# Opening the mixture's first units inside cross attention's last batch, and choosing experts behind the second chunk

**Trace summary.** How to read it: one execution, slowest core, us unless ns; L and a number is a source line. 1 busy time by engine, 2 the same in 40 slices (tenths; PEclk the granted TensorE clock), 3 DMA queues, 4 the chain that set the end, 5 groups by cost and what they waited for, 6 DMA issues and landing times. The chain is left out here.

```text
span 3199.8 us, 54077 instructions
## 1 busy us (share of the span) xinstructions
PE 3020.5 (94%) x19362; PEld 2114.6 (66%) x19362; DVE 2136.0 (67%) x4977; ACT 1626.0 (51%) x2781; POOL 737.4 (23%) x852
## 2 busy tenths in 40 slices
PE   4899999999999988999999977999999999999999
PEld 3566666656666654444444426888999999888887
DVE  4777777777777775788888835444666666555543
ACT  2455555555555554466666643334666666433332
POOL 2222222222222221344444321540000000111100
PEclk8899999999999998899999988999999999999999
DMA  4344444544455334577777626973666666766532
GB/s 117 82 92 96 96 102 103 108 91 96 97 106 111 69 79 121 154 214 217 219 208 220 175 96 239 318 268 125 243 247 243 237 239 237 280 223 223 196 126 78
DMA packets 283686, 527.16 MB, mean 165 GB/s; under 512 B 35086, under 2 KB 158734, under 8 KB 278302
## 3 DMA queue, kind: packets, MB, share of 16 engines
q1 hardware_dynamic: 259246, 377.01, 42.6%
q0 software_dynamic: 24176, 146.69, 13.0%
HBM read 294.82 MB, written 130.55 MB: 133 GB/s over the span
## 5 line engine op out<-in xcount | busy, mean ns | idle before, releaser
L556 ACT ACTIVATE d_probs<-d_e 128x512 f32<-128x512 f32 x768 | 417.3, 596 | 419.6 <-PE d_e L845 277.4
L2117 DVE TENSOR_TENSOR f_w_lo<-f_raw,f_w_hi 128x1536 fp32r<-128x1536 f32 (+1 forms) x205 | 349.9, 1707 | 268.9 <-ACT f_w_hi L2063 268.8
L690 DVE CUSTOM_DVE_ANT_0 d_m<-d_m,d_mask_w 128x256 f32<-128x256 f32 x1024 | 402.5, 454 | 72.2 <-PE d_m L868 70.7
L1306 ACT ACTIVATE c_probs<-d_e 128x512 f32<-128x512 f32 x512 | 281.6, 608 | 206.5 <-PE d_e L1495 206.1
L1395 DVE TENSOR_REDUCE c_mx<-d_m 128x1 f32<-128x512 f32 x512 | 320.5, 674 | 80.1 <-PE d_m L1485 79.8
L2310 PE MATMUL f_bank<-f_xh,f_w_hi 128*128 128x512 f32 (+2 forms) x1640 | 341.5, 330 | 22.5 <-DVE f_w_lo L2117 20.0
L2063 ACT CAST f_w_hi<-f_raw 128x1536 fp32r<-128x1536 f32 (+1 forms) x205 | 295.5, 1441 | 122.8 <-PE f_bank L2328 113.2
L2310 PE MATMUL f_bank<-f_xh,f_w_lo 128*128 128x512 f32 (+2 forms) x1640 | 338.7, 329 | 0.0
L2310 PE MATMUL f_bank<-f_xl,f_w_hi 128*128 128x512 f32 (+2 forms) x1640 | 338.0, 328 | 0.0
L2310 PEld LDWEIGHTS f_bank<-f_xh,f_w_hi 128*128 128x128 f32 (+1 forms) x1640 | 263.1, 184 | 56.7 <-issue 22.9
L2310 PEld LDWEIGHTS f_bank<-f_xh,f_w_lo 128*128 128x128 f32 (+1 forms) x1640 | 259.0, 185 | 27.7
(11 more groups left out here) (198 smaller groups left out, 5143.1 us busy)
## 6 DMA issues: line engine op xcount, KB each, us to landing
f_raw<-weights_in SPq DMA_DIRECT2D x88, 768.0 KB, 5.1
d_q_st<-d_q_tr SPq DMA_DIRECT2D x128, 256.0 KB, 5.4
x_sorted_scratch<-d_mask_w SPq DMA_DIRECT2D x78, 256.0 KB, 4.4
f_rows_in<-x_sorted_scratch SPq DMA_DIRECT2D x78, 256.0 KB, 3.0
y_sorted_scratch<-f_acc SPq DMA_DIRECT2D x78, 256.0 KB, 2.5
d_x_sb<-x_in SPq DMA_DIRECT2D x64, 256.0 KB, 4.4
d_q_st<-d_q_tr SPq DMA_DIRECT2D x128, 128.0 KB, 5.1
c_k_st<-c_kh SPq DMA_DIRECT2D x128, 128.0 KB, 3.2
```

What stands on the lines that cost most here:

```text
L556: a.activation(probs[:, g % PSLOTS, gi, :], e_ps[e % 2][:], ACT.Exp, scale=HD ** -0.5).then_inc(e_free[e % 2], 1)
L690: ins = v.tensor_tensor_reduce(half, half, mask_w[:], 1.0, LOWEST, ALU.add, ALU.max, mx[:, h % 2, br, first + a, t:t + 1])
L1306: a.activation(probs[g % PSLOTS][:, j, :], e_ps[e % 2][:], ACT.Exp, scale=XROWS ** -0.5).then_inc(e_free[e % 2], 1)
L2117: v.tensor_tensor(w_of(w_lo, u), raw_of(u), w_of(w_hi, u).bitcast(F32), ALU.subtract).then_inc(w_lo_done, 1)
```

**Starting point.**

- time, median of 3 (lowest to highest): 3198.44 us (3196.68 to 3204.59)
- profiled execution: its time, its span: 3201.6 us, 3199.8 us
- TensorE busy: 3020.5 us, 94%
- VectorE busy: 2136.0 us, 67%
- ScalarE busy: 1626.0 us, 51%
- mean granted TensorE clock: 0.973
- chain that ended last: TensorE 39% of the span, nearly all of it lines 2310 (gate, up) and 2328 (down)

**Task.**

```python
x = x + attn(layernorm(x), wq, wk, wv, wo, lambdas)        # 32 heads, differential, causal
x = x + xattn(layernorm(x), ctx, ctx)                      # softmax over channels, 8 groups of 32 rows
x = x + ffn(layernorm(x), ...)

# ffn
probs = softmax(x @ gate_w.T);  top_w, top_i = top_k(probs, 2)
h = silu(x @ w_gate[e]) * (x @ w_up[e]);  expert_out[e] = h @ w_down[e]      # 8 experts of 352
sh = silu(x @ sw_gate) * (x @ sw_up)                                          # shared, 1408
out = sum_e combine[e] * expert_out[e] + (sh @ sw_down) * sigmoid(x @ shared_gate_w)
```

**Patch.** The mixture gets fixed places in the memory that cross attention has stopped using and takes over the attention stages' PSUM banks. Each of its engine programs is split into `opening(b, q)`, called behind every step of cross attention, and `main()`, the second block. B is 16, so (B - 1, q) is the last batch and (B, q) the steps behind it. The openings hold the first two units' weights and rows, `gate_up` of units 0 and 1, `down` of unit 0, and the third unit's cast; the loads of the third to fifth unit's weights are issued there too. In `main()` the choice of the experts moves from the front to behind the second unit, and `weigh`, the counts, ranks and places come one unit later than before. In cross attention, each pair of score products changes order.

```diff
         def step(b, q):                                    # cross attention, TensorE
             for j in range(4):
+                if g is not None:
+                    score_by_key(g, j)
                 if scores:
                     score_by_query(*scores[j])
-                if g is not None:
-                    score_by_key(g, j)
...
                 later(at, q)
+                opening(at, q)
...
+        def opening(b, q):                                 # SyncE
+            if (b, q) == (B - 1, 1):
+                sp.wait_ge(tail.st_used, B + 2)
+                sp.wait_ge(tail.xt_stored, 65)
+                for u in shared[:2]:
+                    load_weights(u)
+                load_x(0)
+            if (b, q) == (B, 0):
+                sp.wait_ge(tail.v_used, B + 3)
+                load_weights(shared[2])
+            if (b, q) == (B, 2):
+                for u in shared[RAW:RAW + 2]:
+                    load_weights(u)
...
-            load_x(0)
-            for u in shared[:RAW]:
-                load_weights(u)
...
+        def opening(b, q):                                 # ScalarE
+            if (b, q) == (B - 1, 2):
+                act.wait_ge(tail.st_used, B + 2)
+                weights_hi(units[0])
+            if (b, q) == (B - 1, 3):
+                weights_hi(units[1])
+            if (b, q) == (B, 2):
+                open_up(units[0])
+            if (b, q) == (B, 4):
+                act.wait_ge(tail.t_full, tail.place["context", B - 1, 1][1] + 1)
+                act.wait_ge(tail.lo_ready, 2 * B + 1)
+                hidden_hi(units[0])
+            if (b, q) == (B, 5):
+                weights_hi(units[2])
...
+                if q == 2:
+                    act.wait_ge(chosen, 2)
+                    a.activation(flat(ex[:]), flat(dz[:]), ACT.Exp).then_inc(ex_ready, 1)
...
+        def opening(b, q):                                 # VectorE
+            if (b, q) == (B - 1, 2):
+                dve.wait_ge(tail.v_used, B + 2)
+                dve.wait_ge(tail.st_used, B + 2)
+                weights_lo(units[0])
+            if (b, q) == (B - 1, 3):
+                weights_lo(units[1])
+            if (b, q) == (B, 4):
+                hidden(units[0])
+            if (b, q) == (B, 5):
+                hidden_lo(units[0])
+            if (b, q) == (B, 6):
+                weights_lo(units[2])
...
-            choose()
-            find_members()
-            weigh()
-            for u in units[:FED]:
-                weights_lo(u)
...
-                if q == 2:
+                if q == 1:
+                    choose()
+                    find_members()
+                if q == 3:
+                    weigh()
                     running_counts()
-                if q == 3:
+                if q == 4:
                     ranks()
-                if q == 4:
+                if q == 5:
                     places()
...
+        def opening(b, q):                                 # TensorE
+            if (b, q) == (B, 1):
+                for s in range(2):
+                    pe.wait_ge(tail.m_free[s], used(s) + 1)
+                gate_up(units[0])
+            if (b, q) == (B, 3):
+                gate_up(units[1])
+            if (b, q) == (B, 7):
+                pe.wait_ge(tail.sums_out, B * NT * 2)
+                down(units[0])
...
-            pe.wait_ge(consts, 64)
-            for u in units[:AHEAD]:
-                gate_up(u)
-            count_members()
             for u in units:
                 if q + AHEAD < Q:
                     gate_up(units[q + AHEAD])
-                down(u)
+                if q:
+                    down(u)
+                if q == 2:
+                    pe.wait_ge(consts, 64)
+                    count_members()
```

More of the change, by code:

```diff
@@ L1693, in both, with _ @@
                 later(at, q)
+                opening(at, q)
             finish()
             finish_later()
[L1697 to L1717, removed]
+        with nc.Block() as block:
+            @block.sync
+            def _(sp):
+                both(first.sync, second.sync, third.sync, sp)
+            @block.gpsimd
+            def _(pool):
+                both(first.gpsimd, second.gpsimd, third.gpsimd, pool)
+            @block.scalar
+            def _(act):
+                both(first.scalar, second.scalar, third.scalar, act)
+            @block.vector
+            def _(dve):
+                both(first.vector, second.vector, third.vector, dve)
+            @block.tensor
+            def _(pe):
+                both(first.tensor, second.tensor, third.tensor, pe)
+        with nc.Block() as block:
+            @block.sync
+            def _(sp):
+                third.sync(sp)[1]()
+            @block.gpsimd
+            def _(pool):
+                third.gpsimd(pool)[1]()
+            @block.scalar
+            def _(act):
+                third.scalar(act)[1]()
+            @block.vector
+            def _(dve):
+                third.vector(dve)[1]()
+            @block.tensor
+            def _(pe):
+                third.tensor(pe)[1]()
 class Unit:
@@ L1747, in need, with mlp @@
         eng.wait_ge(semaphore, count)
-def mlp(nc, x2, x3, xt, logits, rank_in, weights, w_exp, x_sorted, y_sorted, ident, causal, prepared, out):
+def mlp(nc, ctx, memory, seam, tail, x2, x3, xt, logits, rank_in, weights, w_exp, x_sorted, y_sorted, ident, causal, prepared, out):
     CHUNKS = SI // P
@@ new lines, in mlp, with sb, sem @@
+    small = [memory["SMALL"]]
+    def sb(n, s, d):
+        if n in memory:
+            return nc.alloc_sbuf_tensor_at("f_" + n, s, d, offset=memory[n])
+        at = small[0]
+        small[0] += -(-math.prod(s[1:]) * (2 if d == BF16 else 4) // 32) * 32
+        return nc.alloc_sbuf_tensor_at("f_" + n, s, d, offset=at)
+    def sem(n):
+        return ctx.enter_context(nc.semaphore("f_" + n))
+    idf = sb("idf", [P, P], F32)
+    xh = [sb(f"xh{i}", [P, DC, TB], F32R) for i in range(2)]
+    xl = [sb(f"xl{i}", [P, DC, TB], F32R) for i in range(2)]
@@ new lines, in mlp @@
+    raw = sb("raw", [P, 2 * RAW_AT], F32)
+    w_hi = [sb(f"w_hi{i}", [P, SECTION], F32R) for i in range(WSLOTS)]
+    w_lo = [sb(f"w_lo{i}", [P, SECTION], F32R) for i in range(WSLOTS)]
+    act_g = [sb(f"act_g{i}", [P, TB], F32) for i in range(HSLOTS)]
+    h = [sb(f"h{i}", [P, TB], F32) for i in range(HSLOTS)]
+    h_hi = [sb(f"h_hi{i}", [P, TB], F32R) for i in range(HSLOTS)]
+    h_lo = [sb(f"h_lo{i}", [P, TB], F32R) for i in range(HSLOTS)]
+    acc = sb("acc", [P, 3, TT, D], F32)
+    rows_in = sb("rows_in", [P, 4, D], F32)
@@ new lines, in mlp @@
+    gt = sb("gt", [P, NTILES, GW], F32)
+    rank_sb = sb("rank_sb", [P, NT * E], F32)
+    tri_raw = sb("tri_raw", [P, P], F32)
+    tri = sb("tri", [P, P], BF16)
+    ones = sb("ones", [P, P], BF16)
+    member = sb("member", [P, NTILES, E], BF16)
+    run = [sb(f"run{i}", [P, 16 + NTILES, E], F32) for i in range(2)]
+    rank = sb("rank", [P, NTILES, E], F32)
+    steps256 = sb("steps256", [P, 16], F32)
+    more = sb("more", [P, E, 16], F32)
+    ends = [sb(f"ends{i}", [P, 4 + E], F32) for i in range(4)]
@@ new lines, in mlp @@
+    lt = early[:, 0:NTILES * 32].rearrange("p (i g) -> p i g", g=32)
+    lg = early[:, NTILES * 32:NTILES * 48].rearrange("p (i g) -> p i g", g=16)
+    eq = early[:, NTILES * 48:NTILES * 56].rearrange("p (i g) -> p i g", g=E)
+    rest = early[:, NTILES * 56:NTILES * 64].rearrange("p (i g) -> p i g", g=E)
+    bank = [*seam.m_ps, seam.t_ps[0], *seam.e_ps, seam.o_ps, seam.t_ps[1]]
+    consts, fills = sem("consts"), sem("fills")
+    x_loaded, acc_loaded = [sem(f"x_loaded{i}") for i in range(2)], [sem(f"acc_loaded{i}") for i in range(3)]
@@ new lines, in mlp, with raw_of @@
+    ys_out, ye_out = sem("ys_out"), sem("ye_out")
+    stored, y_stored = sem("stored"), sem("y_stored")
+    route, counted, member_ready, pos_ready, w_row_ready = (
+        sem("route"), sem("counted"), sem("member_ready"), sem("pos_ready"), sem("w_row_ready"))
+    chosen, ex_ready, gt_ready = sem("chosen"), sem("ex_ready"), sem("gt_ready")
+    scattered = [sem(f"scattered{i}") for i in range(4)]
+    added, fin_step = sem("added"), sem("fin_step")
+    def raw_of(u):
+        if u.kind == "S":
+            at = RAW_AT + SECTION * (u.ordinal % RAW)
+        else:
+            at = RAW_AT * (u.n % 2) + SECTION * u.k
+        return raw[:, at:at + 2 * DC * u.width + D]
@@ new lines, in w_of, with x_free, gate_free, outputs @@
+    def w_of(part, u):
+        return part[u.q % WSLOTS][:, 0:2 * DC * u.width + D]
+    def x_free(at):
+        if at < 2:
+            return 0
+        return last_of[items[at - 2]] + 1
+    def gate_free(u):
+        if u.kind == "S":
+            return u.q
+        return u.q - 1 if u.q - 2 >= E0 else u.q
+    def outputs(u):
+        if u.kind == "S":
+            return bank[0][:], bank[1][:]
+        gu = bank[u.q % 2]
+        return gu[0:u.width, 0:TE], gu[0:u.width, TE:2 * TE]
+    def y_of(kind, n, t):
```

(188 more changed lines are left out.)

534 lines of the change are left out of this document (170 added, 364 removed).

**Predicted.** The prediction took TensorE to be bound at the seam by waits on other engines and loads. A 32.5 us lead, less about 5 us stall and about 2 us extras, left about 25 us: 3174 us, 3165 to 3187 in 8 of 10 cases.

**Outcome.** New time over old: 0.9939, so faster.

The changed kernel takes 3183.38 us (median of 5, 3175.30 to 3185.32) against 3202.59 us for the kernel before (median of 5, 3196.68 to 3204.59): 0.9939 times the time, 95% interval 0.9922 to 0.9956, or 19.2 us less. The profiled execution's span is 3181.6 us against 3199.8 us, 18.2 us less. Mean granted clock 0.977 against 0.973.

A forecast was written before the change was run, and what follows sets the result against it.

The forecast's parts named there:

- the seam bounds the kernel: Between attention block and mixture, TensorE waits on other engines and loads: busy 5.24 us in the last 20 us, then idle 19.96 us.
- its gain reaches the end: Behind the seam the chain of waits is TensorE alone, so what the seam gains should reach the kernel's end.
- the experts' rows: Scattering rows by expert starts earlier by as much as the units do, so the experts should not wait for it.
- The third unit's start near 1923 us: Third unit's gate and up start near 1923 instead of 1952.81, one down product already done: 32.5 us ahead.
- the growth of the attention block's tail by 1 to 2 us: In the attention block's tail, casts and a down product between its transposes lengthen its own chain by 1 to 2 us.
- What was to be lost behind that: Behind the third unit's start, about 5 us of stall and about 2 us of other costs, leaving about 25 us.
- a stall behind the choice of the experts: VectorE's 6.5 us choice now precedes the third unit's hidden product, for which the fourth unit's up waits: about 5 us.
- casts, tables and counts: Two extra casts in the last batch, the activation table and the counts: about 2 us lost.
- work put into TensorE's idle stretch: In the last batch, gate and up of two units (about 5.5 us each) and one down (2.72 us) fill TensorE's idle stretch.
- the swap of the two score products: In cross attention, the distance between two key products stays as it was; about nothing expected.
- the rival: In cross attention, the swap costs or gives 0.25 us in each of some 128 steps: 32 us off in either direction.

**Why the prediction was right in direction and range, and its gain a quarter too large.**

The forecast was 3174 us, 24.4 us under the 3198.44 us of the kernel before, in a range from 3165 to 3187 us; the change measured 3183.38 us, 19.2 us under the kernel before (0.9939, interval 0.9922 to 0.9956), whose median had risen to 3202.59 us with two further runs. Of the 9.4 us between forecast and measured time, 5.2 us are gain that did not come and 4.2 us are that shift.

**The main cause.** In the kernel before, the mixture's first casts stood behind the choice of the experts on ScalarE and VectorE and behind a burst of loads; TensorE idled 19.96 us for them, and its third unit started at 1952.81 us. The change loads, casts and subtracts the first weights inside cross attention's last batch, and does not put the choice ahead of unit work again. The third unit starts at 1922.74 us, and 18.2 us of that lead are left when TensorE reaches its steady pace, after which it sets the time to the end (its one longer wait there, 1.5 us, is in both kernels).

By parts, counted in the traces from the last score products of cross attention to the end (1309.0 us before, 1290.9 us in the change): the early loads with all else as before take off 4.4 us, since the first cast then still waits for the choice; the early casts (and two more early loads) another 5.5 us, since TensorE can start at once but its first activation waits behind the choice's exponential; the choice and its exponential behind the first units another 6.8 us; the early products on top of that 1.4 us. Each part rests on one trace of each kernel; in the kernel before and in the one with only the score products swapped, which do the same from there on, the stretch differs by 0.4 us. Early products with the choice in front on VectorE, its exponential left in its late place, give nearly the same as the change, 1291.7 us: TensorE then waits 8.79 us behind the choice, instead of 1.82 us behind the choice and 5.22 us for the sixth unit's weights. So, with the casts early, products early or choice late each gave nearly all of it, and both together about 1 us more. That is shown only with the sixth unit's weights requested late: with them requested first, TensorE waited 2.88 us for the choice again, and what either measure is worth then no run shows. Nor does a run tell the place of the choice from that of its exponential.

**That the seam bounds the kernel, and that its gain reaches the end: right.** TensorE's idle time ahead of gate and up is 12.3 us in the whole run after, all of it in the seam, and behind 1960 us its trace shows no wait for the experts' rows, as forecast.

**The third unit's start near 1923 us: right**, at 1922.74. So was the growth of the attention block's tail by 1 to 2 us: from its last score products to its last transposes it takes 27.22 us instead of 25.85, 1.4 us more, and early casts without early products already made it 27.03 us.

**What was to be lost behind that: mis-sized, 7 us forecast, 14.6 us measured.** The lead at the third unit is 30.1 us (1952.81 less 1922.74) and one down product of 2.7 us, 32.8 us, and 18.2 us stay. The forecast gave 5 us to a stall behind the choice of the experts and 2 us to casts, tables and counts. The traces of the change show in their place, against the steady pace:
- the stall for the third unit's hidden product, behind the choice, as the forecast had it: 2.0 us (1.82 us of idle time), not 5;
- a pause of 5.4 us before the fifth unit (from 1941.47, where its gate would have started at the steady pace, to 1946.85; 5.22 us of idle time), which was not foreseen. The sixth unit's weights were requested only at 1931.87 us, behind 4 MB of rows, and landed at 1941.73; ScalarE's queue held the fourth unit's activation behind that cast and two activation tables. With that one request moved ahead of the rows, the kernel took 3173.48 us instead of 3183.38, and 7.1 us less from the last attention transposes to the end;
- half the clock, which was not counted at all: the granted clock was 0.64 from 1922.74 to 1931.16 us and 0.65 from 1946.85 to 1955.15 us, that is, partly at 1.2 GHz and partly at 2.4 GHz, behind pauses of 4.51 and 5.22 us. Gate and up took 8.4 and 8.3 us there, not 5.44 us: 3.0 and 2.9 us;
- the counts of the experts' members, 0.9 us, and about 0.4 us of small waits.

**That the gain comes from work put into TensorE's idle stretch: wrong as a reason.** The forecast counted the gate and up of two units and a down product as work that leaves the path. With those products put back behind the block's start, and all else as in the change, the kernel took 3183.67 us: TensorE did them while the change waits, for the choice and then for the sixth unit's weights. Whether they would pay once that request comes early was not measured.

**That the swap of the two score products does nothing: right.** Alone it gave 0.9998 (0.9987 to 1.0009), where the rival had feared 32 us.

The two table loads took 1.28 us each in the trace, 0.26 us of exponential between them, and lay on the chain. The page "ScalarE: Activation LUTs" of the Trainium skill, section "What ACT_TABLE_LOAD costs", gives about 1283 ns for the load and about 1380 ns for a drain with it. The load agrees with the trace; no drain shows here, for the first load starts 0.02 us behind the cast ahead of it (1941.76 and 1.47 us, then 1943.25) and the exponential 0.01 us behind that load (1943.25 and 1.28 us, then 1944.54).

What stays open: what the change would take at the full clock throughout. No kernel was made that keeps TensorE busy in its pauses and changes nothing else.

**What to carry to other kernels.**

Where the first work of a stage stands behind something else on a helper engine (here the choice of the experts, ahead of casts on two engines), take that off the queue before moving the main engine's work: early loads alone gave about 5 us of 19, and early TensorE products little more once the choice stood behind the first units and the next weights still came late. After a start is moved forward, follow the next requests in the queue that feeds it: one weight load behind 4 MB of rows that no unit before the twelfth needed cost 7 us, and moving that one request gave it back. And count the clock behind each remaining pause: two pauses of about 5 us cost nearly 3 us each on top of themselves in the trace of the change.

**What the runs showed of the hardware.**

The pauses cost more than they last: behind TensorE's pauses of 4.51 and 5.22 us the granted clock of the next 8.42 and 8.30 us was 0.64 and 0.65, while the 1.82 us pause between them was followed by 1.00. A pause of 2.88 us, in the kernel with the sixth unit's weights requested first, was followed by 0.63 over 4.60 us. What a pause costs behind it is not fixed either: behind the same 4.51 us the third unit's 24 products took 8.42 us in the change and 6.89 us in that kernel, against 5.44 us at the steady pace. The windows of the change (engines' busy us and counts, granted TensorE clock, DMA share, GB/s):

```profile
1922.74:1931.16 8.42, 8.42 (x25) 6.64 (x25) 6.54 (x9) 2.59 (x3) 0.00 (x0) 0.64 1.09 332
1931.16:1941.47 10.31, 8.49 (x37) 6.49 (x35) 5.06 (x14) 0.62 (x1) 0.00 (x0) 1.00 1.05 397
1941.47:1946.85 5.38, 0.16 (x2) 0.03 (x1) 1.87 (x2) 4.89 (x5) 0.00 (x0) 0.91 0.45 152
1946.85:1955.15 8.30, 8.30 (x24) 6.58 (x25) 4.06 (x8) 2.59 (x3) 0.00 (x0) 0.65 0.46 172
```

And equal programs differ by some microseconds long before the seam. The attention block's last transposes started anywhere from 1911.01 to 1918.89 us in the eight traces. The change and the kernel with the sixth weights early run the same instructions up to there, and lie 6.95 us apart. Up to 1175 us the exponentials of self attention (line 556) start within 1.3 us of each other in the two; the first one of cross attention (line 1306) starts at 1298.44 us in the one and at 1291.66 us in the other. Between them, where the two attention stages hand over, the granted clock from 1200 to 1300 us was 0.70 in the one, with 426 products done, and 0.80 in the other, with 460:

```profile
1200.00:1300.00 100.00, 87.43 (x426) 42.37 (x427) 57.37 (x150) 41.49 (x74) 15.87 (x18) 0.70 0.40 102
```

```profile
1200.00:1300.00 100.00, 85.57 (x460) 42.82 (x462) 64.66 (x164) 47.25 (x84) 20.14 (x22) 0.80 0.45 113
```

So a single span says little about 5 us here; the stretch from the last score products to the end says more.
